# Scores of the cross attentions from per-head queries on two halves of the partitions, without keys folded into the query weights

### Which function is being tuned?

```python
def _mha(q_in, kv_in, wq, bq, wk, bk, wv, bv, wo, bo):
    Q = (q_in @ wq + bq).reshape(B, Sq, H, dk).transpose(0, 2, 1, 3)
    K = (kv_in @ wk + bk).reshape(B, Skv, H, dk).transpose(0, 2, 1, 3)
    V = (kv_in @ wv + bv).reshape(B, Skv, H, dk).transpose(0, 2, 1, 3)
    scores = jnp.einsum('bhqd,bhkd->bhqk', Q, K) / math.sqrt(dk)
    probs = jax.nn.softmax(scores, axis=-1)
    attn = jnp.einsum('bhqk,bhkd->bhqd', probs, V)
    return attn.transpose(0, 2, 1, 3).reshape(B, Sq, D) @ wo + bo
# L0: self, cross (no biases), gated MLP; L1: self, cross, MLP; L2: cross; L3: self, cross (8-bit), MLP
x = _L0_xattn_ref(x, ctx_1024, ...)
x = _L1_xattn_ref(ctx_1024, x, ...)
x = _L2_xattn_ref(x, ctx_1024, ...)
x = _L3_xattn_ref(x, ctx_1024, ...)
```

### What was edited?

The keys are no longer multiplied by the query weights, and the bias rows and their split are gone. Each exact cross attention projects its queries (to_q), and VectorE copies them out of PSUM with the bias (x_q). The columns of the weights are reordered so that rows 0 to 63 hold heads of one group and rows 64 to 127 those of the next; a score step covers one tile of queries and eight heads with two products, one on each half of the rows, into two banks. GpSimd builds blocks for 8 heads in place of 16. Maximum, shift and exponential cover the same 616 columns per step, and the steps are 24 before and after. The value products of the cross attentions read all 128 rows of values and probabilities, and the values are zero beyond row 77. There is a fourth buffer for scores, and the offsets LEAD are another set.

```diff
-X_SLOTS = 2
+HALVES = 2
+HALF_HEADS = HEADS // HALVES
+WIDE = HALVES * CHUNK
+X_SLOTS = 3
...
     def cross_attention(a, s, x):
+        x = add("tensor", "to_q", a, s, src, after=[ready])
+        queries = add("vector", "x_q", a, s, after=[x])
+        for e in range(GROUPS // HALVES):
+            for u in range(TILES):
+                x = add("tensor", "x_score", a, s, e, u, after=[queries, blocks_of[a]])
+                x = add("vector", "x_max", a, s, e, u, after=[x])
+                exps[e, u] = add("scalar", "x_exp", a, s, e, u, after=[x])
         for g in range(GROUPS):
-            x = add("tensor", "x_score", a, s, g, src, after=[ready, wq_k[a], bias_rows.get(a)])
-            x = add("vector", "x_max", a, s, g, after=[x, turned.get(g - X_SLOTS)])
-            exps = [add("scalar", "x_exp", a, s, g, after=[x])]
             probs = []
             for pair in range(2):
-                turned[g] = add("tensor", "turn_x", a, s, g, pair, after=exps + [turned.get(g) or turned.get(g - 1)])
+                turned = add("tensor", "turn_x", a, s, g, pair, after=[exps[g // HALVES, u] for u in range(TILES)] + [turned])
...
     def context_scores():
         for a in EXACT_CROSS:
-            blocks = add("gpsimd", "context_blocks", a, after=[keys[a], read])
-            for g in range(GROUPS):
-                read = add("tensor", "context_m", a, g, after=[blocks, read])
-                wq_k[a] = add("scalar", "context_m", a, g, after=[read, wq_k.get(a)])
-            if a in BIASED_CROSS:
-                for g in range(GROUPS):
-                    read = add("tensor", "context_bias", a, g, after=[blocks, read])
-                    hi = add("scalar", "bias_hi", a, g, after=[read, less])
-                    rest = add("vector", "bias_rest", a, g, after=[hi, row])
-                    mid = add("scalar", "bias_mid", a, g, after=[rest])
-                    less = add("vector", "bias_less", a, g, after=[mid])
-                    row = add("scalar", "bias_row", a, g, after=[less])
-                bias_rows[a] = row
+            blocks_of[a] = add("gpsimd", "context_blocks", a, after=[keys[a]])
...
                     elif kind == "x_score":
-                        for u in range(TILES):
-                            out_bank = banks[:, p.place[kind, key] + u, 0:CHUNK]
-                            i = nc.tensor.matmul(out_bank, source(src)[:, 128 * u:128 * u + 128],
-                                                 M[:, EXACT_CROSS.index(a), g, :], start=True, stop=a not in BIASED)
-                            if a in BIASED:
-                                i = nc.tensor.matmul(out_bank, ones[:, :],
-                                                     chunk(bias_rows[:, BIASED_CROSS.index(a), :], g),
-                                                     start=False, stop=True)
+                        pe.wait_ge(*at("x_q", (a, s)))
+                        for b in range(HALVES):
+                            r = slice(HEAD_ROWS * b, HEAD_ROWS * b + HEAD_ROWS)
+                            k = K_BLOCKS[r, EXACT_CROSS.index(a), GROUP * e:GROUP * e + GROUP, :].rearrange("p h k -> p (h k)")
+                            i = nc.tensor.matmul(banks[:, p.place[kind, args] + b, 0:CHUNK],
+                                                 XQ[r, s, 128 * u:128 * u + 128], k, start=True, stop=True)
...
-                                                 v_tile(a, kt)[0:keys(a), GROUP * g + j, :],
-                                                 (head_probs(args, j) if a in SELF else probs(args)[0:CTX, j, :]),
+                                                 v_tile(a, kt)[:, GROUP * g + j, :],
+                                                 (head_probs(args, j) if a in SELF else probs(args)[:, j, :]),
                                                  start=first, stop=last)
...
+                    elif kind == "x_q":
+                        a, s = args
+                        dve.wait_ge(*at("to_q", args))
+                        if a in BIASED:
+                            nc.vector.tensor_scalar(XQ[:, s, :], half(("to_q", args)), col(f"{a}.bq"), None, ALU.add).then_inc(
+                                *mark("x_q", args))
+                        else:
+                            nc.vector.tensor_copy(XQ[:, s, :], half(("to_q", args))).then_inc(*mark("x_q", args))
```

More of the change, by code:

```diff
@@ L105 @@
             ("L3_xattn_ff_b1", 8), ("L3_xattn_ff_b2", 1)] +
-           [(f"{a}.b{w}", BIAS_PARTS if w == "q" and a in EXACT_CROSS else 1) for a in BIASED for w in "qk"] +
+           [(f"{a}.b{w}", 1) for a in BIASED for w in "qk"] +
            [("max_rows", 1)] + [(f"L3_xattn_d_{w}{i}", 1) for i in "12" for w in "qkvw"])
@@ L162 @@
     "scalar": {"rstd": 0.8, "exp": 0.48, "out_reciprocals": 0.75, "x_exp": 0.58, "x_probs": 0.48,
[L163 removed]
+               "int_exp": 0.76, "turned_probs": 0.91, "cross_exp": 1.58, "turned_cross": 0.9,
                "context_k": 0.2, "spread_k": 0.6, "spread_q": 0.6},
[L165 removed]
+    "gpsimd": {"weight_centred": 1.2, "clear_values": 2.4, "context_blocks": 1.2, "out_scale": 0.7, "mask_q": 0.4, "mask_k": 2.3, "int_round": 0.78, "cross_round": 1.27},
     "sync": {}}
@@ L169 @@
 SAME_ENGINE = 0.02
-BIAS_TAKES = 0.28
 TABLE_LOAD = 1.3
 CHOICE = 0.05
-LEAD = {('load', 2): 195.7, ('load', 3): 102.6, ('load', 4): -52.7, ('load', 5): 33.1, ('load', 7): 36.7,
-        ('load', 8): 4.0, ('load', 9): 8.0, ('load', 10): 3.0, ('identity',): -94.6, ('center_vectors',): 94.1,
-        ('vectors_centred',): 55.6, ('weight_mean', 'L1s'): 27.4, ('weight_centred', 'L1s'): -77.4,
[128 rows of a table removed]
-        ('store', 0, ('x_add', ('L3', 0))): -180.6, ('center', 'L3n2', 1): 54.8, ('square', 'L3n2', 1): 45.6,
[9 rows of a table removed]
-        ('store', 1, ('x_add', ('L3', 1))): 29.6}
+LEAD = {('load', 2): -24.0, ('load', 3): -66.0, ('load', 4): 225.0, ('load', 5): 0.5, ('load', 6): -30.8,
+        ('load', 7): 127.0, ('load', 8): 11.4, ('load', 9): -41.8, ('load', 10): 93.8, ('identity',): 15.3,
+        ('center_vectors',): 198.3, ('vectors_centred',): -26.1, ('weight_mean', 'L1s'): -17.8,
[112 rows of a table added]
+        ('down', 'L3', 0): -205.7, ('ff_add', 'L3', 0): -9.5, ('store', 0, ('x_add', ('L3', 0))): -200.1,
[9 rows of a table added]
+        ('store', 1, ('x_add', ('L3', 1))): -12.7}
 X_LOADED, WEIGHTS_LOADED, FIRST_LOADS_ISSUED = (4.9, 5.7), (6.0, 14.3), 5.5
-SWITCH = {"int_score": "rows", "score": "half", "score_t": "half", "times_v": "quarter", "int_times_v": "quarter", "cross_times_v": "quarter"}
+SWITCH = {"x_score": "half", "int_score": "rows", "score": "half", "score_t": "half", "times_v": "quarter", "int_times_v": "quarter", "cross_times_v": "quarter"}
 SWITCH_TAKES = 0.1
@@ L354, in add @@
             takes = SHIFTED_TAKES[kind]
-        if kind == "x_score" and args[0] in BIASED:
-            takes += BIAS_TAKES
         self.steps.append(Step(engine, kind, args, takes, [x for x in after if x], start))
@@ L498, in cross_attention @@
         src, ready = x
-        outputs, turned, products = [], {}, []
+        outputs, turned, products, exps = [], None, [], {}
+        x = add("tensor", "to_q", a, s, src, after=[ready])
[5 more added lines that the diff above has]
+                exps[e, u] = add("scalar", "x_exp", a, s, e, u, after=[x])
         for g in range(GROUPS):
-            x = add("tensor", "x_score", a, s, g, src, after=[ready, wq_k[a], bias_rows.get(a)])
-            x = add("vector", "x_max", a, s, g, after=[x, turned.get(g - X_SLOTS)])
-            exps = [add("scalar", "x_exp", a, s, g, after=[x])]
             probs = []
             for pair in range(2):
-                turned[g] = add("tensor", "turn_x", a, s, g, pair, after=exps + [turned.get(g) or turned.get(g - 1)])
+                turned = add("tensor", "turn_x", a, s, g, pair, after=[exps[g // HALVES, u] for u in range(TILES)] + [turned])
                 probs.append(add("vector" if moved(a, s, g) == "x_moved" else "scalar", moved(a, s, g), a, s, g, pair,
-                                 after=[turned[g], *probs]))
+                                 after=[turned, *probs]))
             products.append(add("tensor", "times_v", a, s, g, 0, after=probs + products[-1:] + [values[a]]))
@@ L574, in context_scores @@
     def context_scores():
-        read, row, less = None, None, None
         for a in EXACT_CROSS:
-            blocks = add("gpsimd", "context_blocks", a, after=[keys[a], read])
-            for g in range(GROUPS):
-                read = add("tensor", "context_m", a, g, after=[blocks, read])
-                wq_k[a] = add("scalar", "context_m", a, g, after=[read, wq_k.get(a)])
-            if a in BIASED_CROSS:
-                for g in range(GROUPS):
-                    read = add("tensor", "context_bias", a, g, after=[blocks, read])
-                    hi = add("scalar", "bias_hi", a, g, after=[read, less])
-                    rest = add("vector", "bias_rest", a, g, after=[hi, row])
```

(111 more changed lines are left out.)

62 lines of the change are left out of this document (7 added, 55 removed), and 258 rows, old and new, of the table LEAD.

### Where does the old version spend its time?

The page is one execution under the profiler, slowest core; times in us unless marked ns, Lnnn a source line. Parts: engine busy times, 40 slices in busy tenths (PEclk is TensorE's granted clock), DMA queues, the critical chain, the costliest instruction groups (busy, mean ns, idle before and its releaser), DMA issues.

```text
span 354.7 us, 7796 instructions; the slowest of 8 cores (353.1 to 354.7 us)
## 1 busy us (share of the span) xinstructions
PE 333.1 (94%) x2718; PEld 214.5 (60%) x2718; DVE 267.9 (76%) x561; ACT 254.1 (72%) x543; POOL 70.0 (20%) x98
## 2 busy tenths in 40 slices
PE   8999999999999999999999999999999798988796
PEld 7775333334567687643334576676767565766586
DVE  4788989997697556799994497327637989897853
ACT  3775697789556966678889637856873589798784
POOL 9288020000000000000000000000000356454530
PEclk9999999999999999999999999999999899899989
DMA  5960000000000000000000000000000000000000
GB/s 122 242 240 2 1 3 2 0 2 3 0 3 0 2 0 2 2 1 2 3 2 2 1 2 2 0 0 2 0 3 1 2 0 2 3 0 3 2 0 17
DMA packets 3258, 5.95 MB, mean 17 GB/s; under 512 B 790, under 2 KB 1942, under 8 KB 3222
## 3 DMA queue, kind: packets, MB, share of 16 engines
q1 hardware_dynamic: 3222, 5.46, 5.7%
HBM read 5.33 MB, written 0.13 MB: 15 GB/s over the span
## 4 chain that ended last, share of the span: by engine, by line
PE 57%; DVE 31%; ACT 7%; issue 4%; POOL 1%; DVEq 0%; ACTq 0%; POOLq 0%
DVE neg_max L1804 12%; PE banks L1266 8%; PE banks L1391 7%; PE banks L1282 6%; PE banks L1174 5%; PE banks L1353 5%; PE banks L1290 4%; DVE neg_max L1900 4%; PE banks L1322 3%; PE banks L1375 3%; PE banks L1342 3%; PE banks L1206 2%; DVE L1s_terms L1921 2%; PE banks L1197 2%; ACT probs L1566 2%
## 5 line engine op out<-in xcount | busy, mean ns | idle before, releaser
L1804 DVE TENSOR_REDUCE neg_max<-banks 128x2 f32<-128x1024 f32 x64 | 76.6, 1216 | 8.4 <-PE banks L1342 8.1
L1566 ACT ACTIVATE probs<-banks 128x512 f32<-128x512 f32 x128 | 69.9, 591 | 12.1 <-PE banks L1375 11.5
L1174 PE MATMUL banks<-mean_weights 128*128 128x128 f32 x306 | 51.4, 309 | 1.1 <-POOL eps L1076 1.0
L1174 PEld LDWEIGHTS banks<-mean_weights 128*128 128x128 f32 x306 | 44.5, 215 | 8.3 <-issue 5.2
L1132 POOL TENSOR_TENSOR hidden<-hidden,out_sums 128x256 f32<-128x256 f32 x10 | 7.3, 727 | 206.7 <-ACT out_sums L1579 206.7
L1391 PE MATMUL banks<-probs,v_ones 128*32 128x256 f32 x512 | 40.4, 390 | 0.0
L1149 POOL TENSOR_SCALAR probs<-probs,prob_reciprocals 128x512 f32<-128x512 f32 x32 | 24.6, 778 | 34.8 <-DVE prob_reciprocals L1913 34.7
L1607 ACT ACTIVATE probs<-banks,neg_max_scaled,quant_scalars 128x512 f32<-128x512 f32 x32 | 24.7, 782 | 8.5 <-DVE neg_max_scaled L1905 8.3
L1735 DVE TENSOR_REDUCE neg_max<-banks 128x8 f32<-128x616 f32 x24 | 19.0, 792 | 12.0 <-PE banks L1269 9.4
L1353 PE MATMUL banks<-parts,term_rows 128*128 128x256 bf16 x192 | 24.8, 273 | 0.5 <-DVE parts L1712 0.5
L1266 PE MATMUL banks<-wq_context_k,x 128*128 128x308 f32 x64 | 21.8, 432 | 0.5 <-DVE parts L1739 0.5
(11 more groups left out here) (181 smaller groups left out, 703.7 us busy)
## 6 DMA issues: line engine op xcount, KB each, us to landing
weights<-weights_in SPq DMA_DIRECT2D x3, 512.0 KB, 10.4
weights<-weights_in SPq DMA_DIRECT2D x3, 256.0 KB, 10.3
weights<-weights_in SPq DMA_DIRECT2D x1, 704.0 KB, 7.1
weights<-weights_in SPq DMA_DIRECT2D x1, 448.0 KB, 10.0
weights<-weights_in SPq DMA_DIRECT2D x2, 192.0 KB, 7.0
term_rows<-term_rows_in SPq DMA_DIRECT2D x4, 96.0 KB, 3.5
weights<-weights_in SPq DMA_DIRECT2D x1, 320.0 KB, 10.5
x<-x_t SPq DMA_DIRECT2D x2, 128.0 KB, 2.6
```

What stands on the lines that cost most here:

```text
L1174: nc.tensor.matmul(banks[:, place, 0:128], mean_w[:, :], mean_w[:, :], start=True, stop=True)
L1566: nc.scalar.activation(P[:, p.place["probs", (a, s, g, kt)], SEQ * e:SEQ * e + SEQ], bank(("score_t", args)), ACT.Exp, scale=SCALE[a]).the ...
L1804: nc.vector.tensor_reduce(nmax[:, ATTENTIONS.index(a), s, u, h:h + PAIR], banks[:, place:place + PAIR, :], AX.X, ALU.max, negate=True).the ...
```

### What were the times without the change?

| | |
|---|---|
| median of 3 runs | 356.92 us (356.69 to 361.91) |
| profiled execution: its own time, its span | 356.67 us, 354.7 us |
| TensorE busy | 333.1 us (94%) |
| VectorE busy | 267.9 us (76%) |
| ScalarE busy | 254.1 us (72%) |
| GpSimd busy | 70.0 us (20%) |
| chain that ended last, by engine | PE 57%, DVE 31%, ACT 7%, issue 4%, POOL 1% |
| fp32 score products of the cross attentions (L1266) | 8% of the chain |
| row maxima of the exact self attentions (L1804) | 12% of the chain |

### What was predicted before the run?

TensorE was taken to set the pace in the cross attentions, TensorE and VectorE jointly from 14 to 90 us. 356.9 - 10.5 (cross attentions) - 8.5 (folding) gave about 338 us, range 329 to 348.

### Did it help?

New time over old: 0.9537, so faster.

The kernel after takes 341.43 us (median of 4 runs, 341.03 to 342.43) against 357.06 us before; the ratio is 0.9537, with an interval of 0.9452 to 0.9621. That is about 15.6 us less.

What follows compares the result with a forecast made beforehand.

Steps and rivals of the forecast that it cites:

- Two fp32 products on 64 rows each run side by side: Cross attention scores: the two 64-row halves overlap like the 50-row bfloat16 products, leaving 24 x 0.52 = 12.5 us.
- the count of columns that the prediction used: TensorE times by columns, four passes for fp32 and one for bfloat16: 0.52 us for 308 fp32 columns.
- Three quarters of the 14 us that TensorE loses in the cross attentions become time: Cross attentions: TensorE loses 14 us after paying 2.6 us for query projections; 10.5 us of it counted as gain.
- the longer way to the first score: Cross attentions: first turn waits for two rounds of maximum, shift, exponential and the query copy; reason for counting three quarters.
- Folding the keys ahead of time costs 8.5 us, which go with it: Preparation between 14 and 90 us: folding, bias products, split and copies go; part fills gaps, so 8.5 us counted.
- Value products on 128 rows cost nothing: Cross attention value products: 128 rows instead of 77 stream the same columns, so no cost.

### Why the prediction held, and which of its steps did not

The measured outcome is 341.4 us in place of 357.1, where 338 us (329 to 348) was forecast. The main cause is that TensorE, which sets the pace in the cross attentions, has the two fp32 score products of a step side by side on two halves of its rows: with each score product on all 128 rows again, in the same order, the kernel took 350.05 us, so the halves are worth 8.6 us. The remaining 6 to 7 us come from the folding of the keys left out together with a new order. The first self attention, in which the folding stood, ends 10.5 us earlier with both. Neither did it alone: without the folding in the old order the kernel took 361.2 us, and the new instructions with the old table of offsets took 362.6 us. How much of this part is the missing work and how much a better table is open.

- **Two fp32 products on 64 rows each run side by side.** This was inferred from bfloat16 products of 50 rows, and it held. The 96 records of 308 columns are busy for 16.9 us, against 28.8 us on all rows in the same kernel, and a further step of two products adds 0.52 us. The row that the inference went by, four of the bfloat16 products in 0.42 us, did not carry it alone: by the count of columns that the prediction used, four products of 256 columns one after the other stream for 0.43 us. What carries it is that a single such product is recorded at 0.27 us, so that four in a row would be recorded at about 0.60 us; this is an estimate from the step of 0.11 us between full-row bfloat16 products (six in 0.82 us).
- **Three quarters of the 14 us that TensorE loses in the cross attentions become time.** Size and reason were both off. With full rows the score products are busy for 11.9 us more and the kernel takes 8.6 us more, which is again about three quarters. But TensorE as a whole is busy for only 8.3 us more (320.9 against 312.6 us on one core), so nearly everything that TensorE really loses becomes time. What the sum left out is the change of shape. Where one group of half-row products could be compared between the same full-row neighbours, it cost 0.09 us in front and 0.20 us behind, so that a lone step saved 0.22 us and not 0.52. The reason given, the longer way to the first score, is not it: leaving out the query projections and their copies gained only 1.3 us (340.1 us). By landmarks, the stretch from the last transposed score of the first self attention to the last value product of the cross attentions took 169.1 us before, 169.9 us with full rows and 163.2 us after. So the kernel after gained 5.9 us there and not 10.5, and without the halves it would have gained nothing there; why the bias products, which are gone too, show no gain of their own is open.
- **Folding the keys ahead of time costs 8.5 us, which go with it.** This step failed. The work was added up and a large part of it was taken as time, without asking what would stand in its place. With the folding left out of the kernel before and nothing else moved it took 361.2 us, 4.8 us more than before: TensorE was busy for 6.20 of 9 us from 28 to 37 us, and its granted clock was 0.50 from 37 to 55 us. That was the slowest core. On the fastest, where the clock was back at 1.00 from 46 us, the span was 351.7 us, 1.4 us less than before, so the low clock ate what the missing work may have given; how much that was is open. With the list made anew from the old table it took 358.1 us: the clock stayed at 1.00, but 14.26 us from 14 to 50 us went into filler products (without use, put where TensorE would wait), and the transposed scores started at 47.2 us and not at 37.3 us. With the twenty products kept and only the copies and the bias split left out it took 358.4 us, so the work of VectorE and ScalarE was not what the stage waited for.
- **What the new table does.** The prediction had no term for the table, which was a part of the diff. In the kernel after the transposed scores of the first self attention run from 33.6 to 83.1 us, before from 37.3 to 93.6 us; with the old table on the new instructions from 50.0 to 96.9 us, and the kernel took 21.2 us more than with the new one. That the exponentials and value products fill the place of the folding fits these times and is not shown by a run.
- **Value products on 128 rows cost nothing.** Right: on 77 rows the kernel took 341.7 us.

That the sum came within 4 us is in part luck. It took 10.5 us for the cross attentions and 8.5 us for the folding; by landmarks the gain was 5.9 us in the first and 10.5 us in the second, and the second came only with a table that the sum did not know of.

The gain of the halves hangs on the order as well. With no table of offsets in either kernel the change is worth 10.3 us (423.3 to 413.0 us), but none of it shows where the halves act: the first self attention ends 19.2 us earlier (98.1 us and not 117.3), and the stretch with the cross attentions takes 207.4 us in place of 200.3. A part of these 19.2 us is the clock, 0.81 from 14 to 50 us in the kernel with the folding and 1.00 in the one without. With the old table on the new instructions the stretch took 168.8 us against 169.1 before, so there too the gain of the halves does not show. The kernel before with the new table, or with a table fitted to it without the folding, was not tried, nor were the halves alone with keys still folded.

### What carries over to other kernels?

Work that fills waits of the engine that sets the pace is not saved by leaving it out: ask which step moves into its place, and whether that step is ready by then; here the same removal cost 4.8 us in one order and went with a stage 10.5 us shorter in another. Look at the clock of every core too, since the slowest core sets the time. In a program whose order is fitted by a table, compare two versions with both tables and with none before a part of the difference is put down to the instructions. Products that need at most 64 rows are worth pairing on two halves where TensorE sets the pace (8.6 us here), and less or nothing where it does not. They are worth more in long runs, so that the change of shape, 0.3 us there and back, is paid once for many.

### What was not expected of the hardware?

- Less work made TensorE slower. Without twenty products of 308 fp32 columns the granted clock fell to 0.50 from 37 to 55 us, the lower of its two levels, 1.2 GHz, after a stretch with 6.20 of 9 us busy, and the longest wait of TensorE that the trace shows from 14 to 37 us is 1.36 us; with these products it was 1.00 from 14 to 90 us. It stayed low although TensorE was busy for 15.92 of the 18 us, and it came back sooner on other cores that ran the same program (from 46 us on core 4). The Trainium skill, "TensorE: Matmul & The Clock Gate", Part 1: The HAM clock gate, says that "the default state is throttled, and activity releases the throttle". The fall agrees with that; why the clock stayed low for so long is open.
- A change between products on all rows and products on half of them costs time beyond the columns: in the place compared, 0.09 us in front of a group of half-row products and 0.20 us behind it (0.72 us from the start of a step to the start of the next full-row product, against 0.52 us that a further step adds). With full rows in the same place the step took 1.03 us, its two products and no more. The Trainium skill, "TensorEngine Tiling (Array Packing)", Key Properties, says that changing the tiling mode drains TensorE and that different tiles can load and multiply in parallel. The trace agrees with both, the second by the busy time of 16.9 us against 28.8 us on all rows.
- fp32 products of 64 rows pair as bfloat16 ones of 50 rows do, although each of them is two records.
